# A two-layer vision kernel in float32: a 128 + 64 split of the channels in attention, and another division of the folding work in the patch stage

### What does this kernel compute?

```python
# layer 0 (cut)
xn = _ln(xs, g1, b1)                       # (2, 16384, 192)
qkv = xn @ wqkv_w + wqkv_b                 # 192 -> 3*192, 4 heads of 48
shuf = take_along_axis(qkv, sort_idx)      # sorted by category
attn = softmax(q2 @ k2.T * hd ** -0.5)     # in groups of 256 rows
o = attn @ v2                              # put back in order, then
x_aca = o @ proj_w + proj_b
out = shortcut + x_atd + x_aca + x_ffn     # x_ffn: 5x5 depthwise convolution
# layer 1 (cut)
xc = conv1x1(x, w1, b1)                    # 192 -> 64 channels
for nw in (4, 8, 12):                      # windows a side
    s = H // nw; k = s + H % nw            # 32/32, 16/16, 10/18
    u4 = windows(xc, nw, s, k)
    a = se(conv1x1(u4, w2, b2), wse1, wse2) + dwconv3x3(u4, wpos, bpos)
    folded = zeros.at[hidx, widx].add(a)
    out_list.append(folded / cnt)          # only nw = 12 overlaps
out = conv1x1(concatenate(out_list, axis=1) + x, w3, b3)
```

### Which lines change?

In attention the 192 channels are split 128 + 64 instead of 96 + 96. The last 64 channels of each row are loaded a second time, so that after the turn they lie in partitions 0 to 63 and in 64 to 127; the products of queries on the one and of keys on the other alternate. A group has 4 products over 128 rows and 4 over 64 for queries and keys, where it had 8 over 96. In the patch stage GpSimd begins to slice for the 12-set when ScalarE has sliced its half of the 8-set; the 8-set is stored in 16 pieces, one behind each of 16 chunks; GpSimd folds 14 rows and VectorE the last four after its last chunk; the halving at the end is gone. In the last stage VectorE multiplies each half turn of `field` by a row of shares (1, 0.5 or 0.25) before the sum, the input has three buffers, and sums, products, bias and stores go by halves of 512 pixels. Weights, biases and semaphore counts that go with this are left out here.

```diff
--- before.py
+++ after.py
...
-        wqk = sb("wqk", [KC, 2, 4, P])
-        wqkg = sb("wqkg", [KC, 2, 4, P])
-        wv = sb("wv", [KC, 2, C])
-        wvg = sb("wvg", [KC, 2, C])
+        FEW = C - P
+        g1 = sb("g1", [P, 2])
+        b1 = sb("b1", [P, 2])
+        b1w = sb("b1w", [P, 2, P])
+
+        wqk = sb("wqk", [P, 4, P])
+        wqkg = sb("wqkg", [P, 4, P])
+        few_qk = sb("few_qk", [P, 2, P])
+        few_qkg = sb("few_qkg", [P, 2, P])
+        wv = sb("wv", [P, 2, C])
+        wvg = sb("wvg", [P, 2, C])
...
                     sp.wait_ge(s_X, g + 1)
-                    sp.dma_start(xs[:, half, :, :], xs_v[bass.ds(g, 1)]
+                    sp.dma_start(xs[:, half, :, 0:C], xs_v[bass.ds(g, 1)]
+                                 .rearrange("a p t c -> (a p) t c")).then_inc(xs_in[half], 16)
+                    sp.dma_start(xs[:, half, :, C:2 * P], xs_v[bass.ds(g, 1), :, :, P:C]
                                  .rearrange("a p t c -> (a p) t c")).then_inc(xs_in[half], 16)
...
                 def rows_turned(gg, half, f):
-                    te.wait_ge(xs_in[half], gg * 16 + 16)
+                    te.wait_ge(xs_in[half], gg * 32 + 32)
                     te.wait_ge(s_xc, f + 1)
                     for t in range(QT):
-                        for k in range(2):
-                            mm = nc.tensor.transpose(pX[:, k, t * P:(t + 1) * P], xs[:, half, t, k * KC:(k + 1) * KC],
-                                                     ident[:, :])
+                        px = slice(t * P, (t + 1) * P)
+                        nc.tensor.transpose(pX[:, 0, px], xs[:, half, t, 0:P], ident[:, :])
+                        mm = nc.tensor.transpose(pX[:, 1, px], xs[:, half, t, P:2 * P], ident[:, :])
                     mm.then_inc(s_X, 1)
 
                 def queries_keys(f):
                     te.wait_ge(s_xc, f + 2)
                     te.wait_ge(s_qk, f + 1)
                     for m in range(4):
-                        for k in range(2):
-                            mm = nc.tensor.matmul(pQK[:, m, :], wqkg[:, k, m, :], xT[:, k, :], start=(k == 0),
-                                                  stop=(k == 1))
+                        nc.tensor.matmul(pQK[:, m, :], wqkg[:, m, :], xT[:, 0, :], start=(m % 2 == 0), stop=False)
+                    for i in range(2):
+                        for w in range(2):
+                            few = slice(w * FEW, (w + 1) * FEW)
+                            mm = nc.tensor.matmul(pQK[:, 2 * w + i, :], few_qkg[few, i, :], xT[few, 1, :], start=False,
+                                                  stop=(i == 1))
                     mm.then_inc(s_QK, 1)
 
                 def values(f, first=False):
                     if not first:
                         te.wait_ge(s_y, f)
                     for t in range(QT):
-                        for k in range(2):
-                            mm = nc.tensor.matmul(mV[:, t, :], xT[:, k, t * P:(t + 1) * P], wvg[:, k, :],
-                                                  start=(k == 0), stop=(k == 1))
+                        px = slice(t * P, (t + 1) * P)
+                        nc.tensor.matmul(mV[:, t, :], xT[:, 0, px], wvg[:, 0, :], start=True, stop=False)
+                        mm = nc.tensor.matmul(mV[:, t, :], xT[0:FEW, 1, px], wvg[0:FEW, 1, :], start=False, stop=True)
                     mm.then_inc(s_V, 1)
...
+        GP_ROWS = 14
...
-            eng.wait_ge(f8_out, 16)
+            eng.wait_ge(f8_out, 16 * 16)
...
+                gp.wait_ge(s_cut8[1], 4)
                 for y in range(18):
...
-                for y in range(18):
+                for y in range(GP_ROWS):
                     half = y % 2
                     gp.wait_ge(tile_in[half], 16 * (4 + y // 2 + 1))
                     for x0 in (0, 10):
...
                             step(nc.gpsimd.tensor_copy(dst, src))
                         else:
                             step(nc.gpsimd.tensor_tensor(dst, dst, src, ALU.add))
-                    if y + 2 < 18:
-                        load_twelve(y + 2)
+                    load_twelve(y + 2)
                 gp.sem_inc(s_fold, 1)
+                for y in range(GP_ROWS, 16):
+                    gp.wait_ge(s_fold, y - GP_ROWS + 2)
+                    load_twelve(y + 2)
...
                         sp.wait_ge(s_eight, 1)
-                        sp.dma_start(d.f8.rearrange("c (y x) -> c y x", x=W), image[:, 0:H, 0:W]).then_inc(f8_out, 16)
+                    part = i - FIRST[12] - 40
+                    if 0 <= part < 16:
+                        some = slice(part * 8, (part + 1) * 8)
+                        sp.dma_start(d.f8.rearrange("c (y x) -> c y x", x=W)[:, some, :], image[:, some, 0:W]).then_inc(f8_out, 16)
...
-                act.wait_ge(s_fold, 1)
-                halved = lambda v: nc.scalar.activation(v, v, ACT.Copy, scale=0.5)
-                halved(shared_rows(5, 11)).then_inc(s_half[1], 1)
-                act.wait_ge(s_half[1], 1)
-                halved(shared_cols(60, H))
...
+                for y in range(GP_ROWS, 18):
+                    ve.wait_ge(s_fold, y - GP_ROWS + 1)
+                    ve.wait_ge(tile_in[y % 2], 16 * (4 + y // 2 + 1))
+                    for x0 in (0, 10):
+                        if x0:
+                            ve.wait_ge(s_part, y - GP_ROWS + 1)
+                        dst, cols = pixels(field, 12, y, x0)
+                        ins = nc.vector.tensor_tensor(dst, dst, by_pixel(tile[:, y % 2, cols], 12), ALU.add)
+                        ins.then_inc(s_fold if x0 else s_part, 1)
                 place_four(ve, nc.vector.tensor_copy, 0)
-                ve.wait_ge(s_fold, 1)
-                halved = lambda v: nc.vector.tensor_scalar(v, v, 0.5, None, ALU.mult)
-                halved(shared_rows(0, 5)).then_inc(s_half[0], 1)
-                ve.wait_ge(s_half[0], 1)
-                halved(shared_cols(0, 60))
...
-        XB = 2
+        XB = 3
+        OB = 2
+        OT = 2 * (N // TN)
...
-        o = sb("o", [KC, XB, B, 2, TN])
+        o = sb("o", [KC, OB, B, 2, 512])
+        share = sb("share", [P, 2, W])
...
-                for i in range(TURNS):
-                    slot = i % XB
-                    sp.wait_ge(s_o, 8 * (i + 1))
+                for n in range(OT):
+                    slot = n % OB
+                    sp.wait_ge(s_o, 4 * (n + 1))
                     for b in range(B):
...
+                        sp.dma_start(o_v[b, :, :, n * 512:(n + 1) * 512], o[:, slot, b, :, :]).then_inc(o_out[slot], 16)
...
+                for n in range(OT):
+                    i, q = n // 2, n % 2
                     slot = i % XB
-                    te.wait_ge(s_x, i + 1)
-                    for q in range(2):
-                        n = 2 * i + q
-                        if n >= 2:
-                            te.wait_ge(s_o, 4 * (n - 1))
-                        for m in range(2):
-                            for j in range(J):
-                                for b in range(B):
-                                    rows = slice(b * CB, (b + 1) * CB)
-                                    mm = nc.tensor.matmul(pO[0:KC, q, b, m, :], w3[rows, j, m, :],
-                                                          x[rows, slot, j, q * 512:(q + 1) * 512], start=(j == 0), stop=(j == J - 1))
-                        mm.then_inc(s_O, 1)
+                    te.wait_ge(s_x, n + 1)
+                    if n >= 2:
+                        te.wait_ge(s_o, 4 * (n - 1))
+                    for m in range(2):
+                        for j in range(J):
+                            for b in range(B):
+                                rows = slice(b * CB, (b + 1) * CB)
+                                mm = nc.tensor.matmul(pO[0:KC, q, b, m, :], w3[rows, j, m, :],
+                                                      x[rows, slot, j, q * 512:(q + 1) * 512], start=(j == 0), stop=(j == J - 1))
+                    mm.then_inc(s_O, 1)
...
+                for n in range(OT):
+                    slot = n % OB
+                    if n >= OB:
+                        act.wait_ge(o_out[slot], 16 * B * (n // OB))
+                    act.wait_ge(s_O, n + 1)
+                    for m in range(2):
+                        for b in range(B):
+                            nc.scalar.activation(o[:, slot, b, m, :], pO[0:KC, n % 2, b, m, :], ACT.Identity,
+                                                 bias=b3[:, m:m + 1]).then_inc(s_o, 1)
...
+                nc.vector.memset(share[:, 0, :], 1.0)
+                nc.vector.memset(share[:, 1, :], 0.5).then_inc(s_share, 1)
+                ve.wait_ge(s_share, 1)
+                for k in range(2):
+                    cols = share[:, k, 10:120].rearrange("p (v x) -> p v x", x=10)[:, :, 0:8]
+                    ins = nc.vector.memset(cols, 0.25 if k else 0.5)
+                ins.then_inc(s_share, 1)
+                ve.wait_ge(s_share, 2)
+                def kind(y):
```

(95 more changed lines are left out.)

1 line of the change is left out of this document (removed).

### What did one profiled run look like?

How to read it: one execution, slowest core, us unless ns; L and a number is a source line. 1 busy time by engine, 2 the same in 40 slices (tenths; PEclk the granted TensorE clock), 3 DMA queues, 4 the chain that set the end, 5 groups by cost and what they waited for, 6 DMA issues and landing times. The chain is left out here.

```text
span 6699.3 us, 104605 instructions
## 1 busy us (share of the span) xinstructions
PE 5725.5 (85%) x35982; PEld 4174.8 (62%) x35982; DVE 3481.2 (52%) x8322; ACT 2567.2 (38%) x5597; POOL 1700.4 (25%) x1916
## 2 busy tenths in 40 slices
PE   7886768999999999988988889888798985998937
PEld 4544536677777777676776767767687873455412
DVE  6889876555555555532222322321454544977732
ACT  4554533455555555542332423320000002577323
POOL 0009448640000000011102011020222225395621
PEclk8777768999999999989999999995899997999968
DMA  4443652464444420078787787872778775576767
GB/s 105 118 117 91 191 151 72 135 191 114 115 114 115 114 79 28 25 207 250 224 250 225 218 257 218 253 223 95 199 205 216 199 217 215 170 211 165 231 197 238
DMA packets 980109, 1131.44 MB, mean 169 GB/s; under 512 B 245665, under 2 KB 822632, under 8 KB 957546
## 3 DMA queue, kind: packets, MB, share of 16 engines
q1 hardware_dynamic: 722144, 872.29, 43.8%
q0 software_dynamic: 68224, 180.44, 9.1%
q10 hardware_dynamic: 189450, 74.79, 5.0%
HBM read 708.14 MB, written 479.33 MB: 177 GB/s over the span
## 5 line engine op out<-in xcount | busy, mean ns | idle before, releaser
L1717 DVE TENSOR_TENSOR f_g<-f_g,f_h 128x2048 f32<-128x2048 f32 x98 | 224.6, 2292 | 854.6 <-ACT f_g L1660 854.6
L1915 PE MATMUL j_p<-j_w,j_s 128*128 128x192 f32 x3072 | 563.1, 335 | 96.8 <-DMA j_std<-summed_pixels 96.8
L1430 POOL DMA_DIRECT2D f_side<-f_h x392 | 230.4, 595 | 1554.4 <-ACT f_h L1652 753.7
L1915 PEld LDWEIGHTS j_p<-j_w,j_s 128*128 128x128 f32 x3072 | 520.6, 196 | 122.0 <-DMA j_std<-summed_pixels 97.4
L1273 DVE TENSOR_REDUCE a_mxs<-a_pS 128x4 f32<-128x1024 f32 x256 | 313.4, 1224 | 522.4 <-PE a_pS L1112 522.4
L1207 ACT ACTIVATE a_eT<-a_pT 128x512 f32<-128x512 f32 x512 | 305.2, 596 | 683.4 <-PE a_pT L1121 683.4
L1609 PE MATMUL f_pB<-f_h,f_TB 32*128 32x240 f32 x1568 | 457.0, 413 | 113.0 <-DMA f_side<-f_h 45.3
L2487 DVE SCALAR_TENSOR_TENSOR w_pC<-w_u,w_wp,w_pC 128x289 f32<-128x289 f32 (+4 forms) x976 | 467.7, 554 | 81.6 <-PE w_pC L2385 79.3
L1660 ACT ACTIVATE f_g<-f_pB 128x2048 f32<-128x2048 f32 x98 | 183.9, 1877 | 840.3 <-DMA summed_pixels<-f_g 473.7
L2385 PE MATMUL w_pC<-w_u,w_diag 128*128 128x306 f32 (+4 forms) x1376 | 486.9, 492 | 7.8 <-DVE w_acc L2497 7.8
L1199 ACT ACTIVATE a_e<-a_pS,a_nmx 128x256 f32<-128x256 f32 x1024 | 473.9, 474 | 43.4 <-DVE a_nmx L1274 43.3
(11 more groups left out here) (303 smaller groups left out, 12364.5 us busy)
## 6 DMA issues: line engine op xcount, KB each, us to landing
summed_pixels<-f_g SPq DMA_DIRECT2D x98, 1024.0 KB, 12.0
j_s<-summed_pixels SPq DMA_DIRECT2D x128, 768.0 KB
tile_weights<-taps_flat SPq DMA_DIRECT2D x128, 392.0 KB
f_xn<-xhat_tiles SPq DMA_DIRECT2D x98, 512.0 KB, 3.8
f_TA<-tile_weights SPq DMA_DIRECT2D x98, 512.0 KB, 10.3
f_TB<-ring_weights SPq DMA_DIRECT2D x98, 512.0 KB, 11.6
f_g<-xhat_tiles SPq DMA_DIRECT2D x96, 512.0 KB, 3.7
ring_weights<-taps_flat SPq DMA_DIRECT2D x112, 392.0 KB
```

Source lines behind the costliest of these rows:

```text
L1915: nc.tensor.matmul(dst, s[:, n % 2, px, c, b * P:(b + 1) * P], w2[:, c, :], start=(c == 0), stop=False)
```

### How fast was the old version?

| stretch (us from the span's start) | what runs | length | PE busy | DVE busy | ACT busy | POOL busy | PE clock | GB/s |
|---|---|---|---|---|---|---|---|---|
| 1100 to 2650 | attention, the steady part | 1550 | 1461.78 | 885.75 | 776.42 | 247.98 | 0.99 | 114 |
| 5607 to 5724 | slices for the 8-set and the 12-set; the 8-set starts at 5673.0 | 117 | 51.49 | 67.90 | 42.11 | 102.32 | 0.70 | 315 |
| 5817 to 6231 | 12-set, roughly | 414 | 385.54 | 322.25 | 302.54 | 288.12 | 0.98 | 183 |
| 6231 to 6380 | 4-set, fold on GpSimd | 149 | 138.75 | 117.61 | 43.09 | 110.01 | 0.98 | 246 |
| 6380 to 6432 | placing the 4-set, end of the fold, halving | 52 | 0.00 | 19.95 | 25.41 | 17.77 | 0.50 | 198 |
| 6432 to 6456 | last stage, constants | 24 | 1.19 | 1.10 | 0.00 | 4.14 | 0.50 | 187 |
| 6456 to 6699 | last stage, 16 turns | 243 | 185.92 | 55.46 | 76.99 | 25.09 | 0.87 | 225 |

### What was predicted before the run?

TensorE was taken to bound attention, and TensorE or transfers the changed last stage. Savings of 95 + 15 + 18 + 5 + 25 = 158 us gave 6538 us, with a range of 6490 to 6595 us.

### Did it help?

Faster: a run takes 1.5% less time than it did.

The changed kernel takes 6597.74 us (median of 4 runs, 6589.62 to 6611.5) where the kernel before took 6697.17 us in the same runs: a ratio of 0.9853, with a 95% interval of 0.9829 to 0.9876. That is 99 us less. 158 us less were forecast, and the time is just above the range of 6490 to 6595 us. The profiled execution has a span of 6603.4 us (before 6699.3 us) at a mean granted clock of 0.908.

The account below looks back on a forecast made before the run.

Parts of the forecast that it names:

- Attention: Attention stage: queries and keys 0.73 us less in each of 128 groups, 94 us; taken as 95 us less.
- The step that failed: Attention: 0.73 us less a group for queries and keys, 94 us in 128 groups, with no term for the values.
- The step that was right: Attention, queries and keys: alternating halves overlap, 8 records at 0.234 and 8 at 0.143 us, 3.02 instead of 3.75 us a group.
- A lone product over 64 rows: Attention, values: a rival that an unpartnered 64-row product costs more in itself; reordering would leave 6598 us. No chance given.
- the wait for VectorE ahead of them: Attention, before the values: a rival that faster values only lengthen this wait, leaving 6590 to 6600 us. No chance given.
- The start of the patch stage: Patch stage: with GpSimd's slices behind, the sliced 8-set starts about 15 us earlier, since they shared the transfer engines.
- The store in pieces: Patch stage: one big store delayed TensorE 20.2 us and VectorE 20.7 us, the same delay; in pieces 18 us less.
- The end of the patch stage: End of patch stage: the 10.6 us halving goes, VectorE's four fold rows cost about 3 us each; 5 us less.
- The last stage: Last stage: a third buffer leaves TensorE, 197 us, or transfers, 203 us, as limit instead of 243 us; 25 us less.

### Why the prediction missed, and where it was right

**The outcome.** The kernel became 99 us faster, 6697.17 to 6597.74 us. Three quarters of that came from the patch stage (43 us in the trace) and the last stage (28 us). Attention, from which 95 us were expected, gave only 29.5 us by the start of the next stage, and that is where the forecast failed. The main cause of the shortfall: the 128 + 64 split also reached the products of the values, where it makes TensorE change between 128 and 64 rows at every product. Each change costs 0.195 us, three more of them 0.58 us a group, 74 us in 128 groups. With the second product of the values taken over all 128 rows, zeros below, and nothing else changed, the kernel took 6519.51 us, 78 us less, where 6538 had been forecast, and the next stage's first product over 128 rows started 103.1 us earlier than in the kernel before.

**The step that failed.** The prediction counted 0.73 us less a group for queries and keys and took no other change of TensorE's work. The diff shows that the values went from 96 + 96 to 128 + 64 as well, with the two kinds in turn. They have the same number of products and of columns, so the sum had no term for them. In the trace their four products went from 1.50 to 2.08 us, each followed by a gap of 0.23 us in the weight loads; before, there was a gap behind the last alone.

**The step that was right.** For queries and keys the scores' records were the measure: halves of the rows that alternate overlap. The forecast was 0.73 us a group less, and the timeline gives 3.65 to 2.89 us, 0.76 less. (By busy time, which the forecast used, it was 3.75 to 3.13 us, 0.62 less.) Their 64-row products stand directly ahead of the scores, which are on half of the rows too, so that the change that had to be paid before the scores is only paid a little earlier.

**What told the change of rows from other causes.** A lone product over 64 rows might have been dear in itself. With the same products ordered as two over 128 rows and then two over 64, the values took 1.69 us instead of 2.08 and the kernel 6554.33 us, 43 us less; so what costs is the order, and not the product over 64 rows in itself. A gain in the values might have been lost in the wait for VectorE ahead of them, 49.7 us in 99 groups; with the values at 1.50 us that wait was 39.7 us in 104 groups. The whole turn of a group, from scores to scores, took 13.99 us before and 13.73 us after, 13.34 us with the values ordered and 13.16 us with the values over all rows. The Trainium skill, "TensorEngine Tiling (Array Packing)", section Key Properties, says that "mode switching requires drain", a drain of TensorE when the tiling mode changes and not when only the tile does. The trace agrees with both halves of it: gaps between 128 and 64 rows, none between the 64-row products and the scores, which are on half of the rows too. By that rule a cost at the values was to be expected before any run; its size, 0.195 us a change, comes from the runs here.

**The start of the patch stage.** 15 us were forecast and 21.1 came. VectorE's slicing copies fell from 3,068 to 1,026 ns at the median once GpSimd did not slice beside them. With that one wait taken out they were back at 3,078 ns and the kernel took 6613.46 us, 16 us more. The forecast put the gain down to transfers, which GpSimd's slices shared. (The 315 GB/s that it gave for them was all traffic; from 5612 to 5673 us GpSimd's queue moved 12.4 of 21.3 MB.) The trace bears this out on ScalarE: its copies stayed at 1.9 to 2.0 us, yet a round of two copies and the wait for the store went from 12.6 to 7.6 us, all of it in the wait, 8.8 to 3.9 us. VectorE's long copies, which the forecast did not have, held up ScalarE's store directly only in the first round, by about 3 us (they ended at 5619.1 us, ScalarE's at 5616.0); in the later rounds they ended before ScalarE's did. They also moved the stores of the two engines to the same moment, and what that cost no run separates. The Trainium skill, "GPSIMD Engine Reference", section Specifications, says that GpSimd shares its ways into SBUF with VectorE, with contention when VectorE is in a mode that uses two ports or reads two inputs from SBUF. The copies read one input, so only the first of these can apply; no run here shows VectorE's mode, but copies three times as long beside GpSimd fit it.

**The store in pieces.** 18 us forecast, 21.7 measured between the first and the last chunk (702.8 to 681.1 us). The delay of 20.2 us on TensorE and of 20.7 us on VectorE are both absent from the waits after. No run here took this part alone, and the stretch also holds GpSimd's later slices, so that the whole of 21.7 us comes from the pieces is not shown.

**The end of the patch stage.** 5 us forecast, 0.7 came. The mis-sized term is the fold of the last four rows on VectorE: 3 us a row, 12 in all, were taken, and the eight operations took 20 us, 5 us a row, with 4.65 us of waiting for the last rows. The loads of the 4-set are issued in order, and so ScalarE's second batch waited 17.34 us, behind VectorE's first. The 10.6 us of halving that went paid for nearly all of that.

**The last stage.** 25 us forecast, 28.4 measured (266.0 to 237.6 us). The forecast gave two bounds, TensorE with 197 us and transfers with 203 us at 290 GB/s. The trace speaks for the transfers, at a lower rate: the chain goes through the stores of the output, at 252 GB/s with the transfer engines busy for 0.90 of the time, TensorE was busy for 178.8 us, and the 16 turns took 212 us. Each store also frees one of only two output buffers. Whether more of them would shorten the stage was not tried.

**Attention as a whole.** With the attention of before put back, the changed kernel took 6618.04 us, 20 us more, and the next stage's first product over 128 rows started 30.3 us later in the trace. So the split as it was made was still a gain: per group 0.76 us up to the scores and about 0.1 us in the scores themselves, against the 0.58 us lost in the values.

### What carries over to other kernels?

When a contraction is split so that a part fits half of TensorE's rows, count the changes between whole and half rows beside the products: here each cost 0.195 us, more than half of the 0.32 us between two starts of whole-row products of 192 columns. Put half-row products next to each other and next to others of the same kind, and where only one is needed between whole-row ones, fill its rows with zeros. Read the diff for every group of products that a new layout reaches, also where their number stays the same.

### What was not expected of the hardware?

- The change of rows itself: 0.195 us each at a granted clock of 0.99 (values of 2.08, 1.69 and 1.50 us with four, two and one gap; the one that is left comes where 128 output columns change to 48, and it stands in the kernel before as well).
- A product over 128 rows with half of its weights zero was faster in this place than one over 64 rows: 6519.51 against 6597.74 us for the kernel.
- VectorE's copies of 1,024 elements with GpSimd copying beside them took 3,068 to 3,078 ns at the median and up to 6,067 ns, against 1,026 ns without; ScalarE's copies of the same size took 1,972 against 1,921 ns. The copies that place the 4-set showed it too in the kernel before: four of 512 elements took VectorE 5.16 us while GpSimd folded and 1.91 us once it had stopped.
